# Expert tiles of an attention and mixture-of-experts layer: loading eight table entries into registers at once

## What was changed

A helper `table_values` loads up to eight consecutive entries with one call for one engine and states a reason in place of the check of their bounds. SP calls it for `expert_of` and `start_of` before the first loads and at every tile whose number is a multiple of eight; PE and DVE call it for `expert_of` before their loops and at multiples of eight. On PE the call stands behind the second layer of tile t-1, on DVE ahead of the first bias of tile t. The single loads, their compares and their assertions are gone. `last_row_i`, from which the padding rows are placed, is still loaded value by value.

```diff
+BULK = 8
...
+        def table_values(engine, row, t, high):
+
+            return nc.values_load_multi_w_load_instructions(row[0:1, t:min(t + BULK, TILES)], engines=(engine,),
+                                                            min_val=0, max_val=high,
+                                                            skip_runtime_bounds_check_because="counts of at most TOKENS rows bound it")[1]
+
...
-            def load_tile(t, r, reuse):
-                if reuse:
+            def load_tile(t, r, at):
+                if t >= TRING:
                     sp.wait_ge(y_sent[r], ring_count(t - TRING, r))
-                at = sp.value_load(start_of[0:1, t:t + 1], min_val=0, max_val=EXPERTS * REGION)
                 sp.dma_start(xg[r], dispatch_d[bass.ds(at, P), :]).then_inc(xg_loaded[r], 16)
...
-                e = sp.value_load(expert_of[0:1, t:t + 1], min_val=0, max_val=EXPERTS - 1)
...
+            experts = table_values(mybir.EngineType.SP, expert_of, 0, EXPERTS - 1)
             for t in range(AHEAD):
-                load_w1(t, t)
+                load_w1(t, t, experts[t])
+            starts = table_values(mybir.EngineType.SP, start_of, 0, EXPERTS * REGION)
...
             for t in range(AHEAD, TILES):
-                load_w1(t, t % WRING)
-                load_tile(t, t % TRING, t >= TRING)
+                if t % BULK == 0:
+                    experts = table_values(mybir.EngineType.SP, expert_of, t, EXPERTS - 1)
+                    starts = table_values(mybir.EngineType.SP, start_of, t, EXPERTS * REGION)
+                load_w1(t, t % WRING, experts[t % BULK])
+                load_tile(t, t % TRING, starts[t % BULK])
...
-            before_e, e, next_e = None, expert_reg(0), expert_reg(1)
+            experts = table_values(mybir.EngineType.PE, expert_of, 0, EXPERTS - 1)
             for t in range(TILES):
                 up(t, t % 2)
                 if t + 1 < TILES:
                     turn_tile(t + 1, (t + 1) % 2, (t + 1) % TRING)
                 if t:
-                    down(t - 1, (t - 1) % 2, before_e)
-                before_e, e, next_e = e, next_e, (expert_reg(t + 2) if t + 2 < TILES else None)
-            down(TILES - 1, (TILES - 1) % 2, before_e)
+                    down(t - 1, (t - 1) % 2, experts[(t - 1) % BULK])
+                if t and t % BULK == 0:
+                    experts = table_values(mybir.EngineType.PE, expert_of, t, EXPERTS - 1)
+            down(TILES - 1, (TILES - 1) % 2, experts[(TILES - 1) % BULK])
...
-            before_e, e = None, expert_reg(0)
+            experts = table_values(mybir.EngineType.DVE, expert_of, 0, EXPERTS - 1)
             for t in range(TILES):
-                add_bias(t, t % 2, e)
+                before_e = experts[(t - 1) % BULK]
+                if t and t % BULK == 0:
+                    experts = table_values(mybir.EngineType.DVE, expert_of, t, EXPERTS - 1)
+                add_bias(t, t % 2, experts[t % BULK])
                 if t:
                     sum_y(t - 1, (t - 1) % 2, before_e)
-                before_e, e = e, (expert_reg(t + 1) if t + 1 < TILES else None)
-            sum_y(TILES - 1, (TILES - 1) % 2, before_e)
+            sum_y(TILES - 1, (TILES - 1) % 2, experts[(TILES - 1) % BULK])
```

More of the change, by code:

```diff
@@ L483, in _, with load_w1 @@
             sp.wait_ge(table_steps, TABLE_STEPS)
-            def load_tile(t, r, reuse):
-                if reuse:
+            def load_tile(t, r, at):
+                if t >= TRING:
                     sp.wait_ge(y_sent[r], ring_count(t - TRING, r))
-                at = sp.value_load(start_of[0:1, t:t + 1], min_val=0, max_val=EXPERTS * REGION)
                 sp.dma_start(xg[r], dispatch_d[bass.ds(at, P), :]).then_inc(xg_loaded[r], 16)
-            def load_w1(t, r):
+            def load_w1(t, r, e):
                 if t >= WRING:
                     sp.wait_ge(up_done, t - WRING + 1)
-                e = sp.value_load(expert_of[0:1, t:t + 1], min_val=0, max_val=EXPERTS - 1)
                 sp.dma_start(w1_ring[r][:], w1_t.rearrange("p e f -> p (e f)")[:, bass.ds(e * FF, FF)]).then_inc(w1_loaded[r], 16)
+            experts = table_values(mybir.EngineType.SP, expert_of, 0, EXPERTS - 1)
             for t in range(AHEAD):
-                load_w1(t, t)
+                load_w1(t, t, experts[t])
+            starts = table_values(mybir.EngineType.SP, start_of, 0, EXPERTS * REGION)
             for r in range(ROUND - RR, ROUND):
@@ L504, in _ @@
             for t in range(AHEAD):
-                load_tile(t, t, False)
+                load_tile(t, t, starts[t])
             for t in range(AHEAD, TILES):
-                load_w1(t, t % WRING)
-                load_tile(t, t % TRING, t >= TRING)
+                if t % BULK == 0:
[3 more added lines that the diff above has]
+                load_tile(t, t % TRING, starts[t % BULK])
             for r in range(TRING):
@@ L1163, in down @@
                 last.then_inc(down_done, 1)
-            def expert_reg(t):
-                return pe.value_load(expert_of[0:1, t:t + 1], min_val=0, max_val=EXPERTS - 1)
             pe.wait_ge(table_steps, TABLE_STEPS)
@@ L1571, in _ @@
             assert table[0] == TABLE_STEPS, table[0]
-            def expert_reg(t):
-                return dve.value_load(expert_of[0:1, t:t + 1], min_val=0, max_val=EXPERTS - 1)
             def add_bias(t, i, e):
```

## What the kernel has to compute

```python
x = x + _L0_xattn_ref(_layernorm(x), ctx_1024, ...)
x = x + _L0_ffn_ref(_layernorm(x), router_w, w1, b1, w2, b2)

def _L0_ffn_ref(x, router_w, w1, b1, w2, b2):
    logits = jnp.einsum('td,ed->te', xf, router_w)
    top_vals, top_idx = jax.lax.top_k(logits, 2)
    probs = jax.nn.softmax(top_vals, axis=-1)
    for e in range(8):
        w = jnp.sum(jnp.where(top_idx == e, probs, 0.0), axis=-1)
        h = jax.nn.gelu(jnp.einsum('td,fd->tf', xf, w1[e]) + b1[e], approximate=False)
        y = jnp.einsum('tf,df->td', h, w2[e]) + b2[e]
        out = out + w[:, None] * y
```

## Where the time went without the edit

| | |
|---|---|
| median of 3 runs | 453.98 us (451.2 to 454.31) |
| profiled execution | 456.62 us; its span on the core 454.5 us |
| mean granted TensorE clock | 0.891 |
| PE busy | 340.3 us (75%) |
| DVE, ACT, POOL busy | 266.8, 229.6, 237.5 us (59%, 51%, 52%) |
| expert tiles (first transpose to last second layer) | about 266 to 430 us |

### Its profile

How to read it: one execution, slowest core, us unless ns; L and a number is a source line. 1 busy time by engine, 2 the same in 40 slices (tenths; PEclk the granted TensorE clock), 3 DMA queues, 4 the chain that set the end, 5 groups by cost and what they waited for, 6 DMA issues and landing times. The chain is left out here.

```text
span 454.5 us, 12407 instructions
## 1 busy us (share of the span) xinstructions
PE 340.3 (75%) x3715; PEld 268.5 (59%) x3715; DVE 266.8 (59%) x819; ACT 229.6 (51%) x536; POOL 237.5 (52%) x380
## 2 busy tenths in 40 slices
PE   2636789989898988888822049999898999989700
PEld 0213456656565656566512049988897988889700
DVE  7335788879888878686457614444443444434335
ACT  1311658868586767567601026655554655546500
POOL 7784253533367665577577705554554654535500
PEclk9999989999999898888755559999999999989955
DMA  4695434655436352111011445565555555555269
GB/s 133 133 242 165 132 97 136 139 150 151 123 106 172 93 148 61 58 36 46 25 48 49 111 124 170 174 179 166 174 161 180 176 165 176 176 158 176 80 213 342
DMA packets 57120, 63.01 MB, mean 139 GB/s; under 512 B 14109, under 2 KB 40116, under 8 KB 56896
## 3 DMA queue, kind: packets, MB, share of 16 engines
q1 hardware_dynamic: 51584, 53.22, 41.8%
q0 software_dynamic: 4320, 8.47, 5.5%
q10 hardware_dynamic: 1152, 0.53, 0.4%
HBM read 37.65 MB, written 11.88 MB: 109 GB/s over the span
## 5 line engine op out<-in xcount | busy, mean ns | idle before, releaser
L1220 DVE TENSOR_REDUCE shift<-smax 128x4 f32<-128x512 f32 x128 | 86.3, 683 | 38.0 <-PE smax L940 36.8
L715 POOL DMA_INDIRECT result_d<-y_out,stacks x71 | 70.5, 992 | 37.8 <-issue 37.8
L1582 DVE TENSOR_TENSOR probs<-smax,b_cols 128x512 f32<-128x512 f32 x71 | 49.1, 691 | 69.0 <-PE smax L1151 69.0
L786 ACT ACTIVATE probs<-sexp 128x512 f32<-128x512 f32 x128 | 73.9, 593 | 25.3 <-PE sexp L948 24.4
L1151 PE MATMUL smax<-probs,w_ring 128*128 128x128 f32 x568 | 81.5, 288 | 4.2 <-ACT probs L891 1.7
L1160 PE MATMUL sexp<-w_sb,probs 128*128 x568 | 78.6, 282 | 0.7 <-ACT probs L895 0.7
L1151 PEld LDWEIGHTS smax<-probs,w_ring 128*128 128x128 f32 x568 | 71.2, 197 | 11.9 <-issue 10.3
L645 POOL DMA_INDIRECT dispatch_d<-rows_out,row_i x64 | 63.7, 995 | 24.3 <-issue 13.9
L1160 PEld LDWEIGHTS sexp<-w_sb,probs 128*128 128x128 f32 x568 | 70.3, 195 | 2.2 <-issue 0.9
L940 PE MATMUL smax<-stacks 64*128 64x128 bf16 x512 | 53.2, 234 | 20.3 <-DVE shift L1220 10.0
L940 PEld LDWEIGHTS smax<-stacks 64*128 64x128 bf16 x512 | 31.2, 100 | 48.5 <-DVE shift L1220 22.5
(11 more groups left out here) (191 smaller groups left out, 512.4 us busy)
## 6 DMA issues: line engine op xcount, KB each, us to landing
w_ring<-w_t_dram SPq DMA_DIRECT2D x71, 256.0 KB, 3.0
stacks<-kpart SPq DMA_DIRECT2D x48, 128.0 KB
stacks<-qpart SPq DMA_DIRECT2D x48, 128.0 KB, 3.2
stacks<-dispatch_d SPq DMA_DIRECT2D x71, 65.0 KB, 2.4
stacks<-result_d SPq DMA_DIRECT2D x16, 256.0 KB, 5.9
ctx<-ctx_t_dram SPq DMA_DIRECT2D x8, 256.0 KB, 3.0
w_sb<-w_t_dram SPq DMA_DIRECT2D x8, 256.0 KB, 3.3
out_dram<-xs SPq DMA_DIRECT2D x8, 256.0 KB, 6.1
```

Source lines behind the costliest of these rows:

```text
L715: nc.gpsimd.indirect_dma_start(out=result_d, out_offset=bass.IndirectOffsetOnAxis(ap=xg[r][:, D + 1:D + 2].bitcast(U32), axis=0), in_=y_ou ...
L786: nc.scalar.activation(dst, sexp[hp][:], ACT.Exp).then_inc(exp_done, 1)
L1220: nc.vector.tensor_reduce(shift4[n % 2][:, hp, 0, 4 * m:4 * m + 4], smax[hp][:], AX.X, ALU.max, negate=True).then_inc(max_taken, 1)
L1582: nc.vector.tensor_tensor(biased[i].rearrange("p (c t) -> p c t", c=FC), up_ps[i].rearrange("p (c t) -> p c t", c=FC), bias, ALU.add).then ...
```

## A guess before measuring

SP's DMA issue queue was taken to bound the expert tiles. 22.9 us gained in PE's periods, 7.6 lost to eight-value loads and 0.5 gained at the start make 15.8: 453.98 becomes 438 us, range 429 to 446.

## On the chip

Run time went down by 4.8%.

The changed kernel takes 433.22 us (median of 10 runs, 428.94 to 433.87) against 454.09 us (median of 10, 451.2 to 457.27): a ratio of 0.9518, 95% interval 0.948 to 0.9556, so 4.8% faster. That is 20.9 us, or 20.2 to 23.6 by the interval, where 15.8 were forecast; the forecast time was 438, within 429 to 446.

What follows compares the result with a forecast made beforehand.

Steps and rivals of the forecast that it cites:

- SP's queue is the bound, the transfers are exposed only because it is late: Expert tiles: SP's issuing sets 2.21 us per tile; the change makes it 1.1, gathers issued some 8 us ahead.
- PE at 1.91 in seven tiles of eight: PE in the expert tiles: period falls from 2.247 to 1.91 us, 22.9 us gained over 68 tiles.
- The eight-value load at 1.4 us, 0.95 late, 7.6 us lost: PE, every eighth tile: one load takes 1.4 us and delays the first layer by 0.95, eight times.
- the other split that the prediction named: PE's eight-value load with a fixed part of 0.03 us and 0.276 per value: 2.2 us.
- The rule of lateness: PE behind the second layer: a load of duration L makes the next first layer about L - 0.45 us late.
- The rival of a load as cheap as one: Eight values cost what one does, no lateness left: 430.4 us; chance 0.33.
- The load at nearly eight times one: Rival: an eight-value load takes 2.2 to 2.44 us, total 445 to 448 us; chance 0.15.
- the slower case at L over 3.2: Rival: eight-value load of duration L 4.4 us gives 468 us, slower from L = 3.2; chance 0.03.
- DVE hidden: DVE before add_bias, every eighth tile: its load's 0.3 to 0.7 us is covered by PE's lateness; uncovered, 4 us.
- Start 0.5: Start of the expert stage: SP's first gather comes 0.57 us earlier, PE's first load about cancels; 0.5 us gained.
- Transfers: Rival: DMA queueing at 0.68 busy keeps PE waiting 0.2 us per tile, 444 us; chance 0.04.

Runs made afterwards that it cites:

- e1: Changed kernel with PE and DVE put back to single checked loads, only SP loading eight at once: 441.09 us, ratio 0.9685 to the kernel before.
- e2: Changed kernel with SP put back to single checked loads, only PE and DVE loading eight at once: 455.0 us, ratio 1.0024 to the kernel before.
- e6: Changed kernel with sixteen entries per load instead of eight (BULK = 16): 434.5 us, ratio 0.9612 to the kernel before.
- e4: Changed kernel, eight entries at once, with the bounds check left in: 462.24 us, ratio 1.0117 to the kernel before.
- e9: Changed kernel with five entries per load instead of eight (BULK = 5): 440.86 us in one run.
- e5: Changed kernel with four entries per load instead of eight (BULK = 4): 426.74 us, ratio 0.9422 to the kernel before.
- e7: Changed kernel with PE's eight-value load moved ahead of the second layer of tile t-1: 430.1 us, ratio 0.9488 to the kernel before.
- e3: Kernel before, still loading one entry at a time, with the check left out of every table load: 428.69 us, ratio 0.9448 to the kernel before.
- e8: Changed kernel with PE and DVE loading one unchecked value per tile, SP keeping its eight: 431.2 us, ratio 0.9531 to the kernel before.

## Looking back

### Why the prediction was right, and where it wasn't

- *SP's queue is the bound, the transfers are exposed only because it is late*: right, and shown by e1 and e2 from both sides. SP's 1.1 us per tile came out as 1.03, the gather's lead of about 8 us as 8.6.
- *PE at 1.91 in seven tiles of eight*: right, 1.896; 1.0 us more over 68 periods.
- *The eight-value load at 1.4 us, 0.95 late, 7.6 us lost*: **this term was mis-sized.** It measured 0.634 us and 2.2 us lost, 5.4 less. The count of reads was wrong: eight, where two fetches fit the durations. The split of one load into 0.151 of fixed work and a read of 0.154 was wrong too, the other way: on PE four values take 0.334, eight 0.634 and sixteen 1.13, so a fetch is 0.25 to 0.3 and little is fixed, as in the other split that the prediction named (0.03 and 0.276). The two errors partly cancel, which is luck: eight reads at that price would have given its 2.2 us. The rule of lateness held: L - 0.45 gives 0.18 for 0.634 (0.14 to 0.26 at six places, 0.4 and 0.6 at two), 0.64 for the 1.085 of seven values (0.6), 0.68 for e6's 1.13 (about 0.7), 2.5 for the 2.9 to 3.0 from the start of e4's load to its last assertion (2.4 to 2.6 at seven places).
- The rival of a load as cheap as one was nearest in time (430.4), though eight cost twice one. The load at nearly eight times one did not come about for eight values from a multiple of four; e9 shows what it supposed, a fetch for each value, where a load begins elsewhere. Nor did the slower case at L over 3.2; e4, whose checks hold PE's queue for 2.9 to 3.0 us, shows that stops of this length cost the whole gain, and sooner than worked out, by the clock.
- By the Trainium skill (Runtime: NRT & Kernel Launch, section Instruction fetch mechanics) a register load costs some 200 ns per register even in bulk; the Trainium skill means loads from HBM there, those here read SBUF. e9's five values from entry 10 come out as by that price, 1.07 us on SP; the eight of the changed kernel, 0.529, and the four of e5, 0.300, do not. The floor of about 600 ns for a tensor_load that the Trainium skill gives (DMA: Bandwidth & Descriptors, section Latency and other measured facts) isn't seen here: one value takes 0.271.
- *DVE hidden*: right, but not for the reason given. PE's lateness was to cover DVE's load; in e7 PE is late at one place only, and DVE's load, 0.605 us instead of 1.4, costs nothing at the other seven either.
- *Start 0.5*: SP's last wait to the first gather fell from 0.76 to 0.17 us, and gather to first layer from 3.62 to 2.92, 1.3 in all, for PE's first load was 0.8 and not 1.4.
- *Transfers*: landing rose from 2.4 to 3.0 us at the median and no gather after tile 0 is waited for; the lead of 8.6 us covers it. The DMA share was 0.62 from 269 to 401 us, where the rival put 0.68.

With the measured terms the sum is 23.9 - 2.2 + 1.3 = 23.0 us, against the runs' 20.2 to 23.6. The two profiled executions differ by 26.1, which are these 23.0 and the 3.0 ahead of the stage; the medians differ by 20.9. Where the medians lose the other 2 us is not shown, as only one execution of each kernel is profiled.

### What to carry to other kernels

When the chain of waits ends at a transfer, look at the spacing of the issues in the queue that starts it: 1.1 us between two issues, of which 0.34 was the DMA, was the bound here, and the register load and its check, with their gaps, made up half of it. Once the queue is faster than the engine that it feeds (1.61 us against 1.90 in e3), taking more from it brings nothing (129.5 us for the 68 periods in e3 and in e8); then the placing of what is left counts, and a load in PE's queue costs nothing ahead of a wait (e7) and its excess behind it. A check that is cheap per value is dear where eight of them stand in one place, as e4 shows.

### What had not been expected of the hardware

The price of a load of consecutive values into registers goes by fetches, as far as durations show it: 0.271, 0.300, 0.529 and 0.981 us on SP for 1, 4, 8 and 16 values that begin at a multiple of four, but 1.07 for five that don't. And stops of about 2.5 us in TensorE's work, eight of them some 18 us apart, were followed in four cases by a stretch of slower tiles; in the first of them the granted clock was 0.51 (the 1.2 GHz level) and a second layer took 1.91 us instead of 1.06. After the stops of 0.1 to 0.6 us in the changed kernel there were none.
